# A six-stage transformer kernel: the norms of a stage computed in the stage in front of it, and the token sends of the expert stages one slot sooner

## What was changed

- Two `Norm` objects live through the whole program and change roles at each stage's end. A stage uses one and fills the other: VectorE computes the first 56 tiles' `mean` and `rstd` (44 in front of the linear attention) in pieces between the last turns of the stage in front, and the rest in later turns of the stage that needs them. The square root of ScalarE is gone; both roots of the gated attention come from the Newton steps.
- The setup takes statistics of 16 tiles only. The first feed-forward stage takes those of 16 more on VectorE and of 32 on GpSimd (`two_pass_stats`); the sends of the other weights are issued in that stage.
- In the `ffn` and `gau` stages the last turns are unrolled, without work for batches that don't exist.
- The first turns of the linear attention run before the carried expert rows are added, one batch per turn.
- In the expert stages `hot0`, `hot1` and the two sends are one slot sooner, GpSimd makes the first choice before it splits the next tokens, the count takes 4 matmuls per batch in place of 7, and a send waits for `hot` tile by tile.

The diff, cut to its core:

```diff
-                sp.dma_start(k.b1[:, :], d["b1"]).then_inc(b_in, 16)
-                sp.dma_start(k.b2[:, :], d["b2"]).then_inc(b_in, 16)
-                sp.dma_start(k.pos_bias[:, :], d["off_block"]).then_inc(k.rest_in, 16)
-                sp.dma_start(k.rel[:, :], d["rel"].rearrange("n o -> o n").broadcast_to([P, BUCKETS])).then_inc(k.rest_in, 16)
-                for dst, src in k.resident:
-                    sp.dma_start(dst, src).then_inc(k.rest_in, 16)
...
+                act.dma_start(k.b1[:, :], d["b1"]).then_inc(k.b_in, 16)
+                act.dma_start(k.b2[:, :], d["b2"]).then_inc(k.b_in, 16)
+                for i in range(2, 4):
+                    act.dma_start(k.x[:, X_PART * i:X_PART * (i + 1), :], xv[:, X_PART * i:X_PART * (i + 1), :]).then_inc(k.x_in[i], 16)
...
-                for i in range(4):
-                    dve.wait_ge(x_in[i], 16)
-                    for t in range(16 * i, 16 * i + 16):
-                        last = nc.vector.bn_stats(k.stats[:, t, :], k.x[:, t, :])
-                last.then_inc(prepared, 1)
-
-                dve.wait_ge(b_in, 32)
-                nc.vector.tensor_scalar(k.b2_half[:, :], k.b2[:, :], 0.5, None, ALU.mult).then_inc(prepared, 1)
-                dve.wait_ge(prepared, 7)
+                dve.wait_ge(k.x_in[0], 16)
+                for t in range(X_PART):
+                    last = nc.vector.bn_stats(k.stats[:, t, :], k.x[:, t, :])
+                link(last)
+                k.norms[0].columns(dve, chain, 0, X_PART)
...
+    def moments(self, dve, chain, lo, hi):
...
+        chain.link(dve, nc.vector.tensor_tensor(d, st[:, c, 1], st[:, c, 4], ALU.subtract))
+        chain.link(dve, nc.vector.scalar_tensor_tensor(d, d, 0.25 * DIM, d, ALU.mult, ALU.mult))
+        chain.link(dve, nc.vector.tensor_tensor(v, v, d, ALU.add))
+        if self.roots == 2:
+            chain.link(dve, nc.vector.tensor_scalar(self.var[:, 1, c], v, (1.0 + EPS) / DIM, EPS * EPS, ALU.mult, ALU.add))
+        chain.link(dve, nc.vector.tensor_scalar(v, v, 1.0 / DIM, EPS, ALU.mult, ALU.add))
+        chain.link(dve, nc.vector.tensor_scalar(self.r[:, 0:self.roots, c].bitcast(U32), self.var[:, 0:self.roots, c].bitcast(U32),
+                                                -0.5, ROOT_GUESS, ALU.mult, ALU.add))
...
+    def newton(self, dve, chain, lo, hi):
+        nc, c, n = self.k.nc, slice(lo, hi), self.roots
+        tmp, v, r = self.tmp[:, 0:n, c], self.var[:, 0:n, c], self.r[:, 0:n, c]
+        chain.link(dve, nc.vector.scalar_tensor_tensor(tmp, r, -0.5, r, ALU.mult, ALU.mult))
+        chain.link(dve, nc.vector.tensor_tensor(tmp, tmp, v, ALU.mult))
+        chain.link(dve, nc.vector.scalar_tensor_tensor(r, tmp, 1.5, r, ALU.add, ALU.mult))
+
+    def columns(self, dve, chain, lo, hi):
+        self.moments(dve, chain, lo, hi)
+        for _ in range(NEWTON):
+            self.newton(dve, chain, lo, hi)
+
+    def piece(self, dve, chain, lo, hi, n):
+
+        if n == 0:
+            self.moments(dve, chain, lo, hi)
+        else:
+            self.newton(dve, chain, lo, hi)
...
+def two_pass_stats(k, pool, lo, half, off_mean, step, done):
+
+    nc, x, st = k.nc, k.x[:, lo:lo + 8, :], k.stats[:, lo:lo + 8, :]
+
+    def halve(src):
+
+        n = DIM // 2
+        while n > 1:
+            step.link(pool, nc.gpsimd.tensor_tensor(half[:, :, 0:n], src[:, :, 0:n], src[:, :, n:2 * n], ALU.add))
+            src, n = half, n // 2
+
+    halve(x)
+    step.link(pool, nc.gpsimd.tensor_tensor(half[:, :, 0:1], half[:, :, 0:1], half[:, :, 1:2], ALU.add))
+    nc.gpsimd.tensor_scalar(st[:, :, 1:2], half[:, :, 0:1], 1.0 / DIM, None, ALU.mult).then_inc(done, 1)
+    step.link(pool, nc.gpsimd.tensor_scalar(st[:, :, 4:5], half[:, :, 0:1], 1.0 / DIM, None, ALU.mult))
+    step.link(pool, nc.gpsimd.tensor_tensor(off_mean[:, :, :], x, st[:, :, 4:5].broadcast_to([P, 8, DIM]), ALU.subtract))
+    step.link(pool, nc.gpsimd.tensor_tensor(off_mean[:, :, :], off_mean[:, :, :], off_mean[:, :, :], ALU.mult))
+    halve(off_mean)
+    step.link(pool, nc.gpsimd.tensor_tensor(half[:, :, 0:1], half[:, :, 0:1], half[:, :, 1:2], ALU.add))
+    step.link(pool, nc.gpsimd.tensor_scalar(half[:, :, 0:1], half[:, :, 0:1], 0.5, None, ALU.mult))
+    nc.gpsimd.tensor_copy(st[:, :, 2:3], half[:, :, 0:1]).then_inc(done, 1)
+    step.link(pool, nc.gpsimd.tensor_copy(st[:, :, 5:6], half[:, :, 0:1]))
+
...
+                    sp.dma_start(k.pos_bias[:, :], d["off_block"]).then_inc(k.rest_in, 16)
+                    sp.dma_start(k.rel[:, :], d["rel"].rearrange("n o -> o n").broadcast_to([P, BUCKETS])).then_inc(k.rest_in, 16)
+                    for dst, src in k.resident:
+                        sp.dma_start(dst, src).then_inc(k.rest_in, 16)
...
+                    for i in range(4):
+                        pool.wait_ge(k.x_in[2 + i // 2], 16)
+                        two_pass_stats(k, pool, 2 * X_PART + 8 * i, half, off_mean, sum_step, late_stats)
+                        pool.wait_ge(late_stats, 2 * (i + 1))
...
-                norm.vector(dve)
...
+                if first:
+                    dve.wait_ge(k.x_in[1], 16)
                 for b in range(3):
                     normalise(0, b, b % 2)
+                    if first:
+                        raw = raw_stats(X_PART + 6 * b, 6 if b < 2 else 4)
                     split_rest(0, b, b % 2)
                     low_part(0, b, b % 2)
                 normalise(0, 3, 1)
-                with dve.Fori(0, BATCHES, 2) as b:
-                    for s in range(2):
-                        normalise(b + s, 4, s)
-                        split_rest(b + s, 3, 1 - s)
-                        add_out(b + s)
-                        low_part(b + s, 3, 1 - s)
-                        add_bias(b + s)
+                if first:
+                    raw.then_inc(late, 1)
+                    dve.wait_ge(k.b_in, 32)
+                    nc.vector.tensor_scalar(k.b2_half[:, :], k.b2[:, :], 0.5, None, ALU.mult).then_inc(late, 1)
+                    dve.wait_ge(late, 2)
+                    for b in range(24):
+                        turn(b, b % 2)
+                        if b % 8 < PIECES:
+                            lo = X_PART * (1 + b // 8)
+                            hi = X_TILES if b >= 16 else lo + X_PART
+                            if b in (8, 16):
+                                dve.wait_ge(late_stats, b // 2)
+                                dve.wait_ge(sum_step.sem, SUM_STEPS * (b // 4))
+                            norm.piece(dve, chain, lo, hi, b % 8)
+                else:
+                    with dve.Fori(0, BATCHES - 12, 2) as b:
+                        for s in range(2):
+                            turn(b + s, s)
+                    for b in range(BATCHES - 12, BATCHES - 8):
+                        turn(b, b % 2)
+                        norm.piece(dve, chain, AHEAD, X_TILES, b - (BATCHES - 12))
+                for b in range(BATCHES - 8, BATCHES):
+                    turn(b, b % 2, min(4, BATCHES - 1 - b))
+                    if 0 <= b - (BATCHES - 5) < PIECES:
+                        if b == BATCHES - 5:
+                            dve.wait_ge(stat.sem, stat.at(b))
+                        ahead.piece(dve, chain, 0, AHEAD, b - (BATCHES - 5))
                 dve.wait_ge(stat.sem, stat.at(BATCHES - 1))
                 if first:
                     dve.wait_ge(k.rest_in, k.rest_n)
                     nc.vector.tensor_copy(k.tri[:, :], k.tri_in[:, :]).then_inc(late, 1)
...
-                with pe.Fori(0, BATCHES, 2) as b:
+                with pe.Fori(0, BATCHES - 4, 2) as b:
                     for s in range(2):
-                        up(b + s, 1, (s + 1) % 2)
+                        up(b + s, 1, 1 - s)
                         transpose(b + s, 3, 1 - s)
                         down(b + s, s)
+                for b in range(BATCHES - 4, BATCHES):
+                    if b + 1 < BATCHES:
+                        up(b, 1, 1 - b % 2)
+                    if b + 3 < BATCHES:
+                        transpose(b, 3, 1 - b % 2)
+                    down(b, b % 2)
 
...
-                norm.vector(dve)
-                nc.vector.tensor_scalar(grow[:, :], norm.rstd[:, :], 1.0, None, ALU.add).then_inc(scales, 1)
-                nc.vector.scalar_tensor_tensor(shift[:, :], norm.mean[:, :], -1.0, norm.rstd[:, :], ALU.mult, ALU.mult).then_inc(scales, 1)
-                dve.wait_ge(scales, 2)
+                def residual_scales(lo, hi, at):
+                    nc.vector.tensor_scalar(grow[:, lo:hi], norm.rstd[:, lo:hi], 1.0, None, ALU.add).then_inc(scales, 1)
+                    nc.vector.scalar_tensor_tensor(shift[:, lo:hi], norm.mean[:, lo:hi], -1.0, norm.rstd[:, lo:hi], ALU.mult, ALU.mult).then_inc(scales, 1)
+                    dve.wait_ge(scales, at)
...
+                for b in range(BATCHES - 10, BATCHES):
+                    turn(b, b % 2, min(2, BATCHES - 1 - b))
+                    if b - (BATCHES - 10) < PIECES:
```

(185 more changed lines are left out.)

60 lines of the change are left out of this document (30 added, 30 removed).

## What the kernel has to compute

```python
x = x + 0.5 * ffn(layernorm(x))          # 128 -> 512 -> 128, weights alpha * sign(w), erf gelu
x = x + gated_attention(layernorm(x))    # normed once more inside, with gain and bias
x = x + 0.5 * ffn(layernorm(x))          # the same weights
x = x + 0.5 * moe(layernorm(x))          # 8 experts, top 2, a limit of int(1.2 * 2 * 256 / 8) = 76 rows each
x = x + linear_attention(layernorm(x))   # 16 heads of 64, elu + 1 features, sigmoid gate
x = x + 0.5 * moe(layernorm(x))

def layernorm(x, eps=1e-5):
    m = mean(x); v = var(x)              # over the 128 features of a token
    return (x - m) / sqrt(v + eps)
```

## Where the time went without the edit

| | |
|---|---|
| time, median of 3 runs | 2461.65 us (2461.59 to 2461.82) |
| the profiled execution's own time | 2458.04 us |
| its span | 2456.1 us |
| TensorE busy | 2269.1 us (92%) |
| VectorE busy | 1596.9 us (65%) |
| ScalarE busy | 1306.5 us (53%) |
| GpSimd busy | 719.3 us (29%) |
| mean granted TensorE clock | 0.978 |

### Its profile

The page is one execution under the profiler, slowest core; times in us unless marked ns, Lnnn a source line. Parts: engine busy times, 40 slices in busy tenths (PEclk is TensorE's granted clock), DMA queues, the critical chain, the costliest instruction groups (busy, mean ns, idle before and its releaser), DMA issues.

```text
span 2456.1 us, 48056 instructions
## 1 busy us (share of the span) xinstructions
PE 2269.1 (92%) x14882; PEld 1817.3 (74%) x14882; DVE 1596.9 (65%) x5061; ACT 1306.5 (53%) x2705; POOL 719.3 (29%) x814
## 2 busy tenths in 40 slices
PE   3979998978999999979999999999997889999996
PEld 3969997967767677757777777777776776667676
DVE  5867776776667776556565656565556666676754
ACT  3755555744444444445666666666663444444443
POOL 1202220014547565440000000000000366565754
PEclk9989999989999999999999999999998999999998
DMA  7040000000011111110000000000000001111122
GB/s 256 0 161 1 0 0 0 0 2 18 24 29 40 38 37 39 46 37 1 0 0 0 0 0 0 0 0 0 0 0 0 11 23 36 42 46 47 43 55 73
DMA packets 71011, 67.98 MB, mean 28 GB/s; under 512 B 9712, under 2 KB 58352, under 8 KB 70512
## 3 DMA queue, kind: packets, MB, share of 16 engines
q1 hardware_dynamic: 61648, 47.68, 6.2%
q0 software_dynamic: 8192, 16.79, 3.0%
q10 hardware_dynamic: 1056, 2.10, 0.3%
HBM read 32.47 MB, written 34.08 MB: 27 GB/s over the span
## 4 chain that ended last, share of the span: by engine, by line
PE 49%; DVE 2%; issue 2%; ACT 1%; POOL 0%; DMA 0%; ACTq 0%; POOLq 0%; DVEq 0%
PE moe_bank L1628 6%; PE moe_bank L1614 5%; PE lin_bank L1008 5%; PE moe_bank L1618 5%; PE lin_bank L934 5%; PE lin_bank L942 4%; PE lin_bank L953 4%; PE lin_bank L961 4%; PE lin_bank L984 3%; PE lin_bank L1000 2%; PE moe_bank L1602 2%; PE lin_bank L971 1%; ACT lin_xT L1071 0%; DVE all_x L1455 0%; POOL all_landed L1446 0%
## 5 line engine op out<-in xcount | busy, mean ns | idle before, releaser
L1692 ACT ACTIVATE moe_fc<-moe_bank,all_b_fc 128x380 f32<-128x380 f32 (+2 forms) x512 | 262.8, 513 | 314.0 <-PE moe_bank L1614 303.8
L1804 DVE SCALAR_TENSOR_TENSOR moe_act<-moe_bank,all_b_moe_gate,moe_fc 128x380 f32<-128x380 f32 (+2 forms) x512 | 270.3, 531 | 202.9 <-PE moe_bank L1618 113.0
L1618 PE MATMUL moe_bank<-moe_rowsT,all_w_gate 128*128 128x380 f32 (+2 forms) x1024 | 348.7, 422 | 6.7 <-DVE moe_act L1804 6.7
L1614 PE MATMUL moe_bank<-moe_rowsT,all_w_fc 128*128 128x380 f32 (+2 forms) x1024 | 353.9, 427 | 0.0
L1628 PEld LDWEIGHTS moe_bank<-all_w_proj,moe_act 128*128 128x128 f32 x2688 | 318.2, 194 | 12.5 <-ACT moe_act L1699 1.8
L1628 PE MATMUL moe_bank<-all_w_proj,moe_act 128*128 128x128 f32 x2688 | 325.8, 277 | 1.4 <-ACT moe_act L1699 1.4
L1446 POOL DMA_INDIRECT all_landed<-rows_out,all_take_at x256 | 266.5, 1041 | 128.7 <-issue 126.8
L1618 PEld LDWEIGHTS moe_bank<-moe_rowsT,all_w_gate 128*128 128x128 f32 x1024 | 185.8, 190 | 94.7 <-DVE moe_act L1804 9.2
L1524 POOL TENSOR_SCALAR moe_hot<-all_slot_ids,moe_slot 128x608 bf16<-128x608 f32 x120 | 219.3, 1835 | 88.0 <-issue 53.2
L1171 POOL COPY lin_xn_ones<-lin_xn 128x254 f32<-128x254 f32 x32 | 12.8, 401 | 741.0 <-PE lin_bank L942 737.5
L1699 ACT ACTIVATE moe_act<-moe_act 128x760 f32<-128x760 f32 (+2 forms) x256 | 181.5, 709 | 90.8 <-DVE moe_act L1804 90.7
(11 more groups left out here) (219 smaller groups left out, 4421.6 us busy)
## 6 DMA issues: line engine op xcount, KB each, us to landing
rows_out<-moe_expert_out SPq DMA_DIRECT2D x80, 128.0 KB
rows_out<-all_zeros SPq DMA_DIRECT2D x1, 9728.0 KB, 28.0
rows_out<-moe_expert_out SPq DMA_DIRECT2D x80, 62.0 KB
all_landed<-rows_out,all_take_at POOLq DMA_INDIRECT x256, 2.7
out<-all_x SPq DMA_DIRECT2D x5, 640.0 KB
rows_out<-moe_expert_out SPq DMA_DIRECT2D x48, 64.0 KB
all_w_fc<-in_w_fc SPq DMA_DIRECT2D x1, 2048.0 KB, 9.5
all_w_gate<-in_w_gate SPq DMA_DIRECT2D x1, 2048.0 KB, 13.2
```

What stands on the lines that cost most here:

```text
L1614: nc.tensor.matmul(bank[FC + j % 2][:, 0:c.width], k.w_fc[:, e, j * P:(j + 1) * P], rowsT[:, c.n % 2, e, 0:c.width], start=True, stop=True ...
L1618: nc.tensor.matmul(bank[GATE + j % 2][:, 0:c.width], k.w_gate[:, e, j * P:(j + 1) * P], rowsT[:, c.n % 2, e, 0:c.width], start=True, stop= ...
L1692: nc.scalar.activation(fc[:, j, 0:c.width], bank[FC + j % 2][:, 0:c.width], ACT.Identity, bias=k.b_fc[:, e * MC + j:e * MC + j + 1]).then_ ...
L1804: nc.vector.scalar_tensor_tensor(act_in[:, i % 2, j, 0:c.width], bank[GATE + j % 2][:, 0:c.width], k.b_moe_gate[:, e * MC + j:e * MC + j + ...
```

## Measured

About level: a run takes 0.49% more time than it did.

The changed kernel takes 2474.1 us (median of 9 runs, 2466.6 to 2479.9) against 2461.7 us of the kernel before (9 runs, 2457.7 to 2464.2): a ratio of 1.0049, 95% interval 1.0035 to 1.0064. It is slower by half a per cent, where 2410 us was forecast.

A forecast was written before the change was run, and what follows sets the result against it. TensorE was taken to set the pace inside every stage, standing still at stage starts for VectorE's norms. Gains of about 61 us less waits for norm pieces (5, 2 and 2) left 52 us: 2410 us, between 2388 and 2432.

The forecast's parts named there:

- fewer counting matmuls and sends one slot sooner: Expert stages: the sends sit idle for 29.0 us in all, of which 9 us were counted as gain.
- norm pieces: VectorE inside the feed-forward loops: TensorE waits for a few pieces, 5 us in the first, 2 in the second, 2 elsewhere.
- The forecast's strongest way to a slower kernel: First 24 feed-forward turns: GpSimd's sums delay VectorE 3 us each, 72 us against 61, about 2474 us; slower by over 0.2%: 0.04.
- 2 elsewhere: Outside the two feed-forward loops: TensorE waits for a few norm pieces, a cost of 2 us.
- its first turn: Linear attention: 6.34 us of waiting for carried rows and a third norm, of which 6 us are gained.
- The head: Before the first matrix input at 36.41: shorter wait, norm operations and setup, 13 us gained together.
- The waits at the starts of the gated attention and the second feed-forward: Stage starts: 7.5 of 11.78 us gained for the two roots, then a 4 us chain saved in the feed-forward stage.
- The expert stages' first transpose and first mask: Expert stage starts: 5.41 us before the first mask and some 3 before the first transpose; 7 us gained each, 14 both.
- the work of batches that don't exist: Three stage ends: spare work falls away, 5 us gained.
- 0.94 for faster: Whole kernel: the chance given to a time faster by over 0.2%.

## Review

### Why the prediction was wrong

**The main cause.** The forecast was 2410 us, the kernel took 2474.1. The routing schedule of the two expert stages accounts for most of the miss: the 0/1 matrices and sends one slot sooner, together with GpSimd's comparison of slot numbers in front of its split of the next tokens, cost 57 us. With those two parts put back and everything else of the change kept, the kernel took 2417.2 us, which is 1.8% faster than before the change and inside the forecast's 2388 to 2432. The two parts nearly add up: putting back only the slots of the matrices and sends took it to 2442.2 us (31.9 us less), putting back only GpSimd's order to 2444.8 us (29.3 us less).

**The step that failed.** The forecast put "fewer counting matmuls and sends one slot sooner" down as a gain of 9 us, out of 29 us that the sends sat idle. It read idle time in front of an operation as time to be had by issuing its inputs sooner. But each engine goes through a fixed list of work, slot by slot. The forecast priced no delay for what then stands behind the moved work, and it put GpSimd's new order at nothing. There were three costs:

- VectorE's matrix (0.83 us) now stands in front of the next routing mask. TensorE's wait for the mask in the expert stages rose from 22.5 us (10.8 of them at the two stage starts) to 43.7 us. With the matrices alone a slot sooner, and the sends and GpSimd's order put back, the kernel lost 16 us (2433.3 against 2417.2), and the mask's wait was 33.5 us against 15.6.
- The sends a slot sooner meet the matrix before VectorE has made it: that wait is 29.1 us, and it is no longer among TensorE's waits with the sends left where they were. It is worth another 11.5 us (2444.8 against 2433.3). Moving the first tile's matrix back behind the mask, with the sends left sooner and the order left changed, gained nothing (2476.4 us): the mask's wait fell to 21.1 us and the matrix's rose to 51.2.
- GpSimd compares before it splits, so the split of the next tokens, whose input VectorE has written earlier in the slot, stands behind slot numbers that come later. GpSimd has no room for that: at one spot of the steady loop, with both parts put back, it is never idle for over 0.30 us in the 11.86 us from one comparison to the next. In the changed kernel it stood still there for 0.78 and 1.04 us, and the cycle took 12.94 us; TensorE's counting came round every 12.97 us in place of 11.87. The rows that VectorE adds come later, too. Its wait for them was 43.9 us, and 16.4 us with the order put back and nothing else; with the old slots it was 58.6 us under the changed order and 22.5 us without it. The wait for the slot numbers itself is not longer there (22.8 against 33.2 us), but the next gather starts 7.1 us behind them in place of 5.0 (medians). The order is worth 25 to 29 us (2442.2 against 2417.2, 2474.1 against 2444.8). How much of that goes by the late rows and how much by the late split isn't shown.

All the waits of TensorE on the expert stages' PSUM tile come to 99.0 us in the changed kernel and 48.6 us with both parts put back: 50 of the 57 us. Before the change it was 78.5 us, with over 20 us at the stage starts, which the change shortened.

**The first feed-forward stage: the mechanism named, the size wrong.** The forecast counted 5 us for norm pieces there and put GpSimd's sums at nothing. From its first tile to that of the gated attention the stage grew by 8.6 us, while the gap at its end shrank by 8.2 us (11.78 to 3.60): 16.8 us of new cost. Nearly all of it comes with GpSimd's sums. With the statistics on VectorE, and the routing schedule put back in both, the stage lost 16.2 us (137.9 to 121.7) and the kernel 16 us (2417.2 to 2401.1, medians). The forecast's strongest way to a slower kernel was this, that the sums hold VectorE up, at 3 us in each of 24 turns, 72 us. They did hold it up, but they were over at 72 us, before half of the 24 turns, and only two turns of TensorE got much longer beside them, by 5.8 and 5.7 us. A third, longer by 3.9 us, stands beside a setup operation of GpSimd that the sums had put off from 79 to 102 us. By its own sum that way ends at 2473 us; that the kernel took 2474 is chance, since the time went elsewhere. The hold-up could have been read ahead of the change: in the trace of the kernel before, beside that same setup operation (at 79.15, 2.36 us), a pair of normalisations at 80.01 took 1.84 us that takes 0.60 us at 36.41.

**Linear attention: not priced.** The forecast gave "2 elsewhere" for norm pieces outside the feed-forward loops. Here the norms aren't in pieces: two chains of 3.6 and 4.0 us stand whole between two turns, and the turns around them are 7.0 and 5.4 us longer. From its first tile to that of the second expert stage, the linear attention gained 6.3 us in its first turn and 3.1 us in the wait at its end (5.29 to 2.18) and was still 4.2 us longer, so 13.6 us were added. In the other six profiled kernels, whose linear attention is the same, it took 817.0 to 820.4 us against 821.6 here and 817.4 before the change, so the addition is 9 to 14 us. No run cut these chains into pieces; that cost is read from the traces alone.

**What was right.** The head, which is the time before the first feed-forward tile, shrank by 18.4 us (13 forecast). The waits at the starts of the gated attention and the second feed-forward fell by 8.2 and 4.2 us (7.5 and 4). The expert stages' first transpose and first mask came sooner by 8.0 us in the first stage (6.24 + 5.41 to 2.71 + 0.94) and 7.6 in the second (5.29 + 5.42 to 2.18 + 0.95), against 7 each. With the old schedule put back, the expert stages are 7 us shorter than before the change, starts and ends left out. Of the change, the merged counting and the wait tile by tile act there, but neither was run by itself, so which of them brought it isn't shown; nor was the work of batches that don't exist run by itself. That 2417.2 us lies in the forecast's range is partly luck: the first feed-forward stage cost 12 us more than counted and the linear attention 7 to 12 us more, while the head gave 5 us more and the two expert loops 15 us, where the forecast had counted 9 with the sends.

The chances were the other fault: 0.94 for faster rested on gains read from single waits, and on costs in the steady loops that no row had priced.

### What to carry to other kernels

In a loop where in-order engines hand work round once a slot, the idle time in front of an operation is no gain to be had by moving its inputs sooner: write down what each engine has in that slot in front of the next hand-over (here the mask and the slot numbers), and price the delay of that. When two schedule changes come along with other work, run the kernel with the schedule as it was first: here 44 us of gain were hidden under 57 us of loss. When spare work goes to GpSimd beside a VectorE that has no slack, look for VectorE operations that got longer, not for idle time, since the hold-up is counted as busy.

### What the runs showed of the hardware

**VectorE operations on SBUF can wait while large ones of GpSimd run, and the profile counts the wait as busy time.** In the changed kernel a `TENSOR_SCALAR` of 128x16 took 1.78 us beside a 1.91 us GpSimd operation and ended with it (37.61 against 37.58); without it, in the run with the statistics on VectorE, it took 0.17 us. A pair of 128x128 took 3.13 us in place of 0.60. A VectorE operation that read one input from PSUM kept its 0.42 us in the same stage. The same happened later, with a setup operation of GpSimd that has nothing to do with norms, where an operation took 2.34 us whose line took 0.17 us on 128x16 at 75.23; the kernel after, VectorE and then GpSimd:

```profile
101.93 2.34 DVE L226 TENSOR_SCALAR all_mean<-all_mean 128x26 f32<-128x26 f32 x1
```

```profile
101.88 2.36 POOL L298 TENSOR_TENSOR all_wv_less_last_row<-all_wv,ffn_wv_last_row 128x1024 f32<-128x1024 f32 x1
```

The Trainium skill says as much in "SBUF — State Buffer", section "Who interferes with whom": the two engines share one pair of ports under an exclusive lock, taken for a whole instruction, and a `tensor_scalar` can be one of the operations that need it. This trace agrees, with 1.78 us against 0.17.

**A VectorE chain of 3.6 us cost TensorE 7 us.** In the linear attention TensorE stood still for 4.21 us behind the first whole norm chain (1201.66 to 1205.23), and then ran at a granted clock of 0.50, which is 1.2 of 2.4 GHz. The timeline and the windows of the kernel after:

```profile
1207.28 1.24 PE L1093 MATMUL lin_bank<-lin_kv,lin_qT 128*128 128x130 f32 x4 [4.21 <-DVE lin_heads L1323]
...
1213.05 0.61 PE L1093 MATMUL lin_bank<-lin_kv,lin_qT 128*128 128x130 f32 x4
```

```profile
1203.00:1207.28 4.28, 0.07 (x1) 0.00 (x1) 3.23 (x16) 1.61 (x3) 0.00 (x0) 0.83 0.00 0
1207.28:1210.00 2.72, 2.72 (x9) 2.22 (x10) 2.24 (x8) 0.00 (x0) 0.00 (x0) 0.50 0.01 3
1210.00:1212.00 2.00, 2.00 (x7) 1.47 (x6) 0.34 (x2) 0.85 (x2) 0.00 (x0) 0.50 0.00 0
```

The same four matmuls took 1.24 us right behind the wait and 0.61 us six us later. That turn grew by 7.0 us: the wait of 4.21 us, and at least 4.72 us run at half clock (the two windows at 0.50), which by an estimate from the 1.24 against 0.61 us are worth some 2.4 us.
